# Adding x to G inside the first layer's loop, the head's relu pair by pair, its products over four column groups, and R twice in the last layer

### Which function is being tuned?

```python
h = conv1x1(concat([x, grid]), p_w, p_b)         # 32 channels
for i in range(4):
    x1 = fourier_layer(h, fw[i])                  # 24 x 12 modes kept
    x1 = relu(conv1x1(x1, w1_w[i], w1_b[i]))
    x1 = conv1x1(x1, w2_w[i], w2_b[i])
    h = h + x1
h = relu(conv1x1(h, q1_w, q1_b))                  # the head: 4 channels
h = conv1x1(h, q2_w, q2_b)                        # 1 channel
```

### Which lines change?

- The 64 transfers of x go out in layer 0, once `mix` has read the weights and four pairs have passed `modes_w1`; the weights of layer 1 are loaded after x has been used.
- GpSimd multiplies x and adds it to `G` in layer 0's loop: three pairs in each of six iterations (pairs 14 to 31, ahead of `add_g`), two in each of seven (pairs 0 to 13, after it). The 18 sign flips of layer 1's weights move into that layer's last three iterations, six in each. `add_g` waits for a further semaphore in every layer.
- In the last layer GpSimd takes the relu of each pair's part of `G` after that pair's `add_g`.
- The head's four rounds are ordered so that successive matmuls go to four column groups; three of them are put before the last `grow`.
- In the last layer odd pairs use a second copy of `R`, in `H`.

```diff
@@ sync: the 64 loads of x now ahead of layer 1's weights
-            sp.wait_ge(mix_pe, L * 9)
-            sp.wait_ge(pe_f, (L - 1) * BP + 8)
+            sp.wait_ge(mix_pe, 9)
+            sp.wait_ge(pe_f, 4)
...
+            sp.wait_ge(x_late, X_LATE)
+            sp.wait_ge(x_ahead, BP)
+            layer_fw(0)
+            layer_w12(1)
+            with sp.Fori(1, L - 2) as l:
+                layer_fw(l)
+                layer_w12(l + 1)
...
@@ tensor: end of the last layer
-            grow(n - 1, relu_of=n)
-            grow(n)
...
+            def head(j):
+
+                pe.wait_ge(T["relu_p"], 8 * j + 8)
+                own_wait()
+                for yh in range(2):
+                    for xl in range(2):
+                        for bpp in range(2):
+                            for xh in range(2):
+                                r = 64 * bpp + 32 * xh
+                                o = ps[r:r + 32, 4 + j, :].rearrange("p (h i z y) -> p h i z y", h=4, i=2, z=2)
                                 a = mm(o[:, :, :, yh, :], fo[:, yh, xl, :], g6[:, 4 * j:4 * j + 4, bpp, :, xh, xl, :],
                                        start=(xl == 0), stop=(xl == 1))
                 a.then_inc(T["h_ps"], 1)
+
+            head(0)
+            grow(n - 1, relu_of=n)
+            head(1)
+            head(2)
+            grow(n)
+            head(3)
...
@@ scalar: the last layer's relu, into R or its second copy
+            def relu_last(n, m):
+                act.wait_ge(pe_b, n + 1)
+                if m:
+                    act.wait_ge(rt_ready, 2 * n - 2)
+                dst = r_last(m).rearrange("p i g w x -> p w (i g) x")
+                for g in range(4):
+                    act.activation(dst[:, 4 * g:4 * g + 4], ps[:, g, :].rearrange("p (w a x) -> p w a x", w=4, x=2), ACT.Relu).then_inc(r_ready, 1)
...
-            act.activation(gf[:, 6144:8192], gf[:, 6144:8192], ACT.Relu).then_inc(T["relu_a"], 1)
...
@@ vector
             def add_g(n, t):
                 ve.wait_ge(pe_g, n + 1)
+                ve.wait_ge(x_ahead, t + 1)
...
-            ve.scalar_tensor_tensor(out=gf[:, c], in0=Ff[:, c], scalar=comp[:, 0:1], in1=gf[:, c], op0=ALU.mult, op1=ALU.add).then_inc(T["relu_d"], 1)
...
@@ gpsimd
+            def add_x(t, count, turn, done):
+
+                x = Ff[:, 0:BP * 256].rearrange("p (t m) -> p t m", m=256)[:, bass.ds(t, count)]
+                g = G[:].rearrange("p a b c d -> p a (b c d)")[:, bass.ds(t, count)]
+                po.tensor_tensor(x, x, comp[:, 0:1].unsqueeze(2).to_broadcast([128, count, 256]), ALU.mult).then_inc(x_mul, 1)
+                po.wait_ge(x_mul, turn)
+                po.sem_inc(waited, 1)
+                po.tensor_tensor(g, g, x, ALU.add).then_inc(done, count)
+
+            def layer_first():
+
+                po.sem_inc(x_ahead, X_LATE)
+                layer_begin(0, 32)
+                with po.Fori(0, 10) as t:
+                    zs_next(0, t)
+                po.wait_ge(load_xg, 16 * 64)
+                po.sem_inc(waited, 1)
+                with po.Fori(0, 6) as t:
+                    zs_next(0, t + 10)
+                    add_x(3 * t + X_LATE, 3, t + 1, x_ahead)
+                with po.Fori(0, 7) as t:
+                    zs_next(0, t + 16)
+                    add_x(2 * t, 2, t + 7, x_late)
+                with po.Fori(0, 4) as t:
+                    zs_next(0, t + 23)
+                po.wait_ge(load_fw, 32)
+                po.sem_inc(waited, 1)
+                with po.Fori(0, 3) as t:
+                    zs_next(0, t + 27)
+                    for u in range(6):
+                        sign_part(6 * t + u)
...
+            l = L - 1
+            layer_begin(l, 16)
+            with po.Fori(0, 2) as t:
+                zs_next(l, t)
             po.memset(Ff[:, 4 * NT:4 * NT + 768], 0.0).then_inc(T["zero"], 1)
             gf = G[:].rearrange("p a b c d -> p (a b c d)")
-            po.wait_ge(load_xg, 16 * 64)
-            for j in range(3):
-                c = slice(2048 * j, 2048 * j + 2048)
-                po.tensor_scalar(Ff[:, c], Ff[:, c], comp[:, 0:1], None, ALU.mult).then_inc(T["relu_x"], 1)
...
-                po.tensor_tensor(gf[:, c], gf[:, c], Ff[:, c], ALU.add).then_inc(T["relu_x"], 1)
...
-                po.tensor_scalar(gf[:, c], gf[:, c], 0.0, None, ALU.max).then_inc(T["relu_p"], 1)
+            for t in range(BP):
+                if t + 2 < BP - 2:
+                    zs_next(l, t + 2)
+                g = gf[:, 256 * t:256 * t + 256]
+                po.wait_ge(g_add, l * BP + t + 2)
+                po.tensor_scalar(g, g, 0.0, None, ALU.max).then_inc(T["relu_p"], 1)
```

More of the change, by code:

```diff
@@ L21 @@
 HR = 16
+X_LATE = 14
 NEG = -3.0e38
@@ L219, in program @@
         g_init = sem("g_init")
+        x_mul = sem("x_mul"); x_ahead = sem("x_ahead"); x_late = sem("x_late")
         mix_pe = sem("mix_pe")
@@ L245, in r_part, with r_last @@
             return R[:].rearrange("p i g w x -> p w (i g) x")[:, 4 * g:4 * g + 4]
+        def r_last(m):
+            return R[:] if m % 2 == 0 else H[:].rearrange("p k x t i -> p (k x t i)")[:, 0:2048].rearrange("p (i g w x) -> p i g w x", i=2, g=32, w=16)
         def zt_part(kyp):
@@ L286, in program @@
         names = ["t_load", "prep", "zero", "w_ps", "w_rdy", "eb3_rdy",
-                 "relu_x", "relu_p", "relu_d", "relu_a",
+                 "relu_p",
                  "h_ps", "h_sb", "xt_ps", "xt_sb",
@@ L337, in _ @@
                                 sp.dma_start(XG[r:r + 113:16, xh, xl], xg[u, z, xh, xl]).then_inc(load_xg, 16)
+            sp.wait_ge(x_late, X_LATE)
[5 more added lines that the diff above has]
+                layer_w12(l + 1)
+            layer_fw(L - 2)
+            sp.dma_start(w1t[:], w12[L - 1, 0, :, :]).then_inc(load_w12, 16)
             sp.wait_ge(T["zero"], 1)
@@ L595, in _ @@
             cols_inv(n, last=True)
-            grow(n - 1, relu_of=n)
-            grow(n)
-            pe.wait_ge(g_add, L * BP + 1)
             pe.wait_ge(T["prep"], 5)
             g6 = G[:].rearrange("p (h r) i (a b) y -> p h r i a b y", r=2, a=2)
[L604 to L614, removed]
+            def head(j):
[7 more added lines that the diff above has]
+                                o = ps[r:r + 32, 4 + j, :].rearrange("p (h i z y) -> p h i z y", h=4, i=2, z=2)
                                 a = mm(o[:, :, :, yh, :], fo[:, yh, xl, :], g6[:, 4 * j:4 * j + 4, bpp, :, xh, xl, :],
@@ L808, in _ @@
             zt_last_copy(n)
[L809 to L814, removed]
+            with act.Fori(0, BP // 2 - 1) as t:
+                for u in range(2):
+                    n = (L - 1) * BP + 2 * t + u
+                    v0_copy(n)
+                    zt_last_copy(n + 1)
+                    relu_last(n, 2 + u)
+            n = (L - 1) * BP + BP - 2
             v0_copy(n)
-            relu(n)
+            zt_last_copy(n + 1)
+            relu_last(n, 2)
+            v0_copy(n + 1)
+            relu_last(n + 1, 3)
             act.wait_ge(g_add, L * BP + 1)
-            gf = G[:].rearrange("p a b c d -> p (a b c d)")
-            act.wait_ge(T["relu_d"], 1)
-            act.activation(gf[:, 6144:8192], gf[:, 6144:8192], ACT.Relu).then_inc(T["relu_a"], 1)
             for j in range(4):
@@ L971, in turn_r, with turn_last @@
                 ve.transpose(RT[:, i].rearrange("p a b c d -> p (a b c d)"), R[:, i].rearrange("p a b c -> p (a b c)")).then_inc(rt_ready, 1)
+            def turn_last(n, m, i):
+                if i == 0:
+                    ve.wait_ge(r_ready, 4 * n + 4)
+                    ve.wait_ge(pe_g, n)
+                ve.transpose(RT[:, i].rearrange("p a b c d -> p (a b c d)"), r_last(m)[:, i].rearrange("p a b c -> p (a b c)")).then_inc(rt_ready, 1)
             def turn_u(n):
@@ L1044, in _ @@
             v1_copy(n + 1)
[L1045 to L1052, removed]
+            turn_last(n, 0, 0)
+            turn_last(n, 0, 1)
+            with ve.Fori(1, BP // 2) as t:
+                for u in range(2):
+                    n = l * BP + 2 * t + u
+                    v1_copy(n)
+                    add_g(n - 2, 2 * t + (u - 2))
+                    turn_last(n - 1, u - 1, 0)
+                    turn_last(n - 1, u - 1, 1)
             n = l * BP + BP - 1
             add_g(n - 1, BP - 2)
-            turn_r(n, 0)
-            turn_r(n, 1)
+            turn_last(n, 1, 0)
+            turn_last(n, 1, 1)
             add_g(n, BP - 1)
[L1060 to L1064, removed]
-            ve.scalar_tensor_tensor(out=gf[:, c], in0=Ff[:, c], scalar=comp[:, 0:1], in1=gf[:, c], op0=ALU.mult, op1=ALU.add).then_inc(T["relu_d"], 1)
             b8 = [128, 8, 64]
@@ L1263, in sign_part, with zs_next, layer_begin @@
                 po.tensor_tensor(c, c, K("sign").unsqueeze(2).to_broadcast([128, 8, C]), ALU.mult).then_inc(w_neg, 1)
-            def layer(l, load_next):
+            def zs_next(l, t):
+                po.wait_ge(pe_f, l * BP + t + 2)
+                po.sem_inc(waited, 1)
```

(35 more changed lines are left out.)

### Where does the old version spend its time?

How to read it: one execution, slowest core, us unless ns; L and a number is a source line. 1 busy time by engine, 2 the same in 40 slices (tenths; PEclk the granted TensorE clock), 3 DMA queues, 4 the chain that set the end, 5 groups by cost and what they waited for, 6 DMA issues and landing times.

```text
span 1231.6 us, 87593 instructions
## 1 busy us (share of the span) xinstructions
PE 1081.9 (88%) x40142; PEld 659.9 (54%) x40142; DVE 893.2 (73%) x1355; ACT 595.7 (48%) x1136; POOL 187.7 (15%) x227
## 2 busy tenths in 40 slices
PE   4779999999589999997699999997799995686895
PEld 2555556555445655564556555655566652353453
DVE  3738888888458888888278888886477775095497
ACT  1535555555145555553255555553577773123252
POOL 0000011111001111110000112110111119530000
PEclk9879999999989999999799999998899998796798
DMA  5000300000002100000003000000036000000001
GB/s 231 2 4 0 153 1 0 0 0 0 5 3 105 48 0 0 0 0 1 5 2 153 0 0 0 0 0 3 4 45 86 6 0 13 1 2 0 1 9 26
DMA packets 41734, 27.93 MB, mean 23 GB/s; under 512 B 39752, under 2 KB 40904, under 8 KB 41160
## 3 DMA queue, kind: packets, MB, share of 16 engines
q1 hardware_dynamic: 41672, 26.97, 7.5%
HBM read 25.92 MB, written 1.05 MB: 22 GB/s over the span
## 4 chain that ended last, share of the span: by engine, by line
PE 74%; DVE 7%; issue 6%; POOL 4%; ACT 3%; DVEq 0%; ACTq 0%; POOLq 0%
PE ps L429 10%; PE ps L505 10%; PE ps L445 10%; PE ps L464 10%; PE ps L475 9%; PE ps L492 9%; PE ps L519 4%; PE ps L538 4%; DVE RT L971 2%; PE ps L705 2%; PE ps L699 2%; ACT R L765 2%; PE ps L724 2%; POOL fws L1303 1%; POOL G L1308 1%
## 5 line engine op out<-in xcount | busy, mean ns | idle before, releaser
L765 ACT ACTIVATE R<-ps 128x512 f32<-128x512 f32 x512 | 271.1, 622 | 209.1 <-PE ps L464 184.1
L971 DVE STREAM_TRANSPOSE RT<-R 128x1024 f32<-128x1024 f32 x256 | 313.4, 1234 | 29.1 <-ACT R L765 23.5
L1259 POOL COPY Zs<-Z 128x288 f32 (+1 forms) x128 | 92.2, 721 | 755.5 <-PE ps L429 695.7
L976 DVE STREAM_TRANSPOSE UT<-ps 128x512 f32<-128x512 f32 x192 | 186.3, 1044 | 0.0
L429 PEld LDWEIGHTS ps<-w1c,Zs 64*32 64x32 f32 x12288 | 133.0, 107 | 97.0 <-issue 96.2
L445 PE MATMUL ps<-cs,Zt 64*64 64x64 f32 x8192 | 156.8, 226 | 8.7 <-issue 4.2
L445 PEld LDWEIGHTS ps<-cs,Zt 64*64 64x64 f32 x8192 | 139.0, 139 | 46.1 <-issue 41.0
L429 PE MATMUL ps<-w1c,Zs 64*32 64x64 f32 x12288 | 155.1, 229 | 9.1 <-POOL Zs L1259 7.3
L505 PE MATMUL ps<-RT,qs 128*32 128x256 f32 x2048 | 138.5, 385 | 17.2 <-ACT R L765 9.3
L464 PE MATMUL ps<-V,cs 25*64 25x512 f32 x2048 | 148.6, 626 | 2.5 <-ACT V L779 1.4
L759 ACT COPY V<-ps 128x512 f32<-128x512 f32 x192 | 105.2, 601 | 77.5 <-PE ps L445 77.5
(11 more groups left out here) (179 smaller groups left out, 918.0 us busy)
## 6 DMA issues: line engine op xcount, KB each, us to landing
fws<-in_fw SPq DMA_DIRECT2D x4, 4608.0 KB, 13.7
fws<-in_x SPq DMA_DIRECT2D x64, 64.0 KB
out<-fws SPq DMA_DIRECT2D x16, 64.0 KB, 2.1
cs<-in_const SPq DMA_DIRECT2D x1, 825.5 KB, 7.9
sm<-in_small SPq DMA_DIRECT2D x1, 435.0 KB, 5.3
fws<-in_ew SPq DMA_DIRECT2D x12, 16.0 KB, 2.1
R<-in_ew SPq DMA_DIRECT2D x1, 192.0 KB, 2.4
pbd<-in_pT SPq DMA_DIRECT2D x4, 0.4 KB
```

The lines of the kernel that those rows point to most:

```text
L765: act.activation(r_part(g), ps[:, g, :].rearrange("p (w a x) -> p w a x", w=4, x=2), ACT.Relu).then_inc(r_ready, 1)
L971: ve.transpose(RT[:, i].rearrange("p a b c d -> p (a b c d)"), R[:, i].rearrange("p a b c -> p (a b c)")).then_inc(rt_ready, 1)
L976: ve.transpose(UT[:, :, 16 * j:16 * j + 16].rearrange("p m c -> p c m"), ps[:, 6 + j, :].rearrange("p (c x) -> p c x", x=32)).then_inc(ut_ ...
L1259: po.tensor_copy(Zs[:, :, :, 0:NKX], Z[:, :, :, bass.ds(t, 1), :].rearrange("p k x a i -> p k (a i) x")).then_inc(zs_ready, 1)
```

### How long did it take before?

| what | value |
|---|---|
| time, median of 3 runs (lowest to highest) | 1229.96 us (1229.7 to 1230.84) |
| the profiled execution's own time | 1233.49 us |
| its span | 1231.6 us |
| TensorE matmul busy | 1081.9 us (88%) |
| VectorE busy | 893.2 us (73%) |
| ScalarE busy | 595.7 us (48%) |
| GpSimd busy | 187.7 us (15%) |
| mean granted TensorE clock | 0.947 |
| chain that ended last | PE 74%, DVE 7%, issue 6%, POOL 4%, ACT 3% |

### Did it help?

The kernel now needs 3.6% less time.

The changed kernel takes 1185.83 us (median of 4 runs, 1184.12 to 1189.78) against 1230.4 us beside it (1229.7 to 1232.78). The ratio is 0.9637, with a 95% interval of 0.9616 to 0.9659: 44.6 us less, between 42 and 47.

A forecast was written before the change was run, and what follows sets the result against it. The prediction took GpSimd to bound the kernel at the last layer's end. From 1229.96 us it took 35.4 (head) and 4 (loop) and added 2 (added wait, contention): 1192.6, stated as 1192.5 us, range 1184 to 1201.

The forecast's parts named there:

- The head: 35.4 us forecast: Behind the last layer's last addition to `G`: of 39.7 us to the head's end, 4.3 remain, saving 35.4 us.
- The 1.2: End of the last layer: rounds 0 to 2, put before the last `grow`, delay it by about 1.2 us.
- The last layer's loop: 4 us forecast: R twice removes the 0.32 us wait ahead of `grow` where that cycle sets the pace: 4 us saved over the loop.
- Layer 0: 2 us forecast: Price in layer 0: x's additions fit beside the copy of `Zs`; 2 us lost to `add_g`'s added wait and contention.
- The extra wait in `add_g`: In `add_g`: the added wait, together with contention, costs 2 us.
- The way to a slower kernel that I had named: Layer 0's 13 iterations: GpSimd's additions or late x load hold back `Zs`, 42 us, ending at 1234; chance of slower 0.03.

### Why was the prediction right, and which sizes were off?

The main cause is GpSimd's serial work at the end of the last layer. Before, GpSimd multiplied x, added it and took the relu in three blocks (5.4 + 4.6 + 5.4 us each) that began after its last `Zs` copy; it was busy 47.96 of 49 us there, and the head ended 39.8 us after the last addition to `G`. In the changed kernel that stretch is 3.07 us. With that work left where it was, and only R twice and the new order of the head's matmuls added, the kernel took 1220.48 us, 11 less than the kernel before beside it; with x added in layer 0, the relu taken pair by pair and three head rounds moved forward as well, 1185.83. So about 34 of the 44.6 us need these moves. The direction, the place and the mechanism were forecast.

**The head: 35.4 us forecast, 36.7 measured.** The forecast let the 39.7 us between the last addition to `G` and the head's end shrink to 4.3: a pair's relu (0.7), the last round (2.1), latencies (0.3), and 1.2 by which the three rounds put ahead delay the last `grow`. The first three came out near: the relu took 0.86 us, the round 1.97, and 3.07 lie between the last addition and the head's end, against 3.1. The 1.2 belongs to the loop's stretch, and no such delay shows there: from the last `Zs` copy to the last addition the changed kernel takes 16.8 us, the kernel with R twice and all rounds at the end 17.9, the kernel before 18.1. In the latter two the last `grow` follows an idle time of 2.9 us and takes 1.94 us at a granted clock of 0.50; in the changed kernel the rounds fill that time, and it takes 1.05 us at a clock of 1.00. No run moves these rounds alone. The other parts of the term were needed: with x added early but the relu in blocks of eight pairs, the kernel took 1198.23 us, about 11 more; with the head's matmuls in the old order, 1196.5 us, about 10 more. In the old order the three early rounds held the last addition up by 6.3 us more, and the last round added 2.6.

The Trainium skill, in "TensorEngine Tiling (Array Packing)", section "Tiling Modes", Key Properties, says that tiles operate independently and can run weight loads and matmuls in parallel. The trace agrees: at a granted clock of 1.00 in both kernels, the last round took 4.57 us with the matmuls of a column group one after the other and 1.93 with successive ones in different groups, 2.4 times less.

**The last layer's loop: 4 us forecast, 8.7 measured.** This is the term that was mis-sized. The forecast counted R twice alone: it takes away the 0.32 us ahead of `grow`, but only where the cycle over R sets the pace, as TensorE was busy 53.82 of 56 us in the loop's first half. That reading of the kernel before was right. Its chain that ended last ran through TensorE and ScalarE's `Zt` copies while x's transfers ran, at 4.77 us a pair (start us, us, what; L429 is `modes_w1`, L445 `rows_inv`, L505 `grow`):

```profile
928.85 1.37 PE ps L429 x72
930.24 0.90 ACT Zt L775 x2
...
931.28 1.16 PE ps L445 x64
...
932.52 1.07 PE ps L505 x16
```

and through the cycle over R (transposes, relu, `grow`, addition) only behind them, from 957 us on, at 4.73 or 4.74:

```profile
990.65 0.19 DVE G L986
...
992.15 1.21 DVE RT L971
993.39 0.61 ACT R L765
...
994.14 1.10 PE ps L505 x16
```

R twice came out near its 4 us: with it, and x still loaded in that loop, the loop took 159.62 us instead of 164.34, 4.7 less. What the forecast put at nothing is that the 64 transfers leave this loop. The fullness that it read was that of a TensorE that runs slower beside them: with R twice and x still loaded there, a pair took 4.62 us while the transfers ran and 4.37 behind them, in the same loop. With both changes the loop took 155.63 us, another 4.0 less. The transfers' leaving gains nothing alone: with R once again and all else changed, the kernel took 1196.84 us, its last loop 164.80, the chain ran through the cycle over R all along, at 4.78 us a pair, and TensorE was busy 52.47 of 56 us in that stretch. So in the first half two costs hid each other, and it took both changes to bring it to 4.37. Against the kernel before, the 25 pairs from the seventh `Zs` copy on gain 9.1 us and the loop's end 1.4 us; the pairs ahead of them take 1.8 us longer, as in every kernel here with R twice, and why is not shown.

**Layer 0: 2 us forecast, 2.4 measured.** The size is right, the reason only in part. The additions cost nothing that can be seen: beside them a pair takes 7.2 to 7.3 us, as in the kernel before, and GpSimd still waits 3.0 us for TensorE in each iteration. The extra wait in `add_g` costs nothing visible either: layers 1 and 2 with the last `mix` take 549.55 us against 549.78. The cost lies where the transfers run: 7.4 to 7.8 us a pair, against 7.2 to 7.3 in the same iterations of the kernel before, 2.2 us over six pairs. Layer 0 as a whole took 264.9 to 266.9 us in the four profiled kernels with x in it and 263.3 and 263.9 in the two without. The way to a slower kernel that I had named, GpSimd or a late load holding `Zs` back, did not come about: TensorE waits for `Zs` four times in the whole kernel, 7.3 us in all, as before.

The sum: I was 6.7 us too high, 1192.5 against 1185.83. By the profiled executions 43.6 us were gained and 37.4 forecast, 6.2 less: 4.7 of that are the loop, 1.3 the head, 1.3 the start and 0.2 layers 1 and 2; layer 0 and the stages behind the head take 0.4 and 0.9 of it back. The start and the stages behind the head, which the change does not touch, differ by as much among the profiled executions of the six kernels, so of this only the loop's part is clearly a miss of the forecast.

### What carries over to other kernels?

When an engine with a low busy share ends the chain with a serial stretch, look for what of that work has its inputs long before; x was an input of the whole kernel and `G` a sum, so its addition could go anywhere, and 3.3 us of it fitted beside a loop of 7.3 us on an engine that idled there. A small wait in front of the busiest engine, repeated at the same size in every pass, can mark a cycle that sets the pace of the loop: walk the cycle (here relu, `grow`, addition, transposes over one buffer) and see in which passes the chain runs through it. Where an engine looks too full for the cycle to matter, ask whether the change itself takes away what fills it: here the transfers left the loop, and R twice then paid in all passes. What is taken off the end of one stage can pay again in the clock: the last `grow`, behind an idle time of 2.9 us, took 1.94 us at a granted clock of 0.50, and 1.05 at 1.00 once head rounds filled that time.

### What did the runs show of the hardware?

**Transfers in small pieces beside a full TensorE.** While the 64 transfers of x run (4.20 MB in 33,280 packets, 126 bytes each), TensorE's loop is slower by up to 0.5 us a pair, in layer 0 of the changed kernel (DMA share 0.69) and in the last loop of the kernel with R twice and x still loaded there (0.57). In layer 0 a matmul's mean is the same beside them and after them (225 ns for `modes_w1`, 228 for `rows_fwd`), and the waits recorded for TensorE are 1.0 us in 46 beside them and 0.7 after. But single groups are longer, and not always the same ones. From TensorE's timeline in layer 0 of the changed kernel, beside the transfers:

```profile
125.37 1.34 PE L502 MATMUL ps<-cs,UT 32*64 32x48 f32 x96
...
130.55 1.46 PE L439 MATMUL ps<-w1c,Zs 64*32 64x64 f32 x96
...
133.02 1.21 PE L502 MATMUL ps<-cs,UT 32*64 32x48 f32 x96
...
138.24 1.20 PE L439 MATMUL ps<-w1c,Zs 64*32 64x64 f32 x96
```

and after them, with GpSimd's additions running:

```profile
162.45 1.21 PE L502 MATMUL ps<-cs,UT 32*64 32x48 f32 x96
...
167.57 1.17 PE L439 MATMUL ps<-w1c,Zs 64*32 64x64 f32 x96
```

What holds these groups up is not shown, and no run here separates it. The Trainium skill, in "SBUF — State Buffer", section "Who interferes with whom", says that transfers do not contend with a compute engine. The trace does not decide whether that holds here: it shows the slowing, 7.4 to 7.8 us a pair beside the transfers against 7.2 to 7.3 without, but not through what.

**The clock behind a wait.** A head round that began after TensorE had idled 8.38 us in the kernel before ran at a granted clock of 0.50, the lower level of 1.2 GHz, in 1063 to 1067 us, and at 1.00 in 1067 to 1073. In the changed kernel the last round follows an idle time of 1.56 us, and the clock was 1.00 in 1018 to 1033. In the kernel with the relu in blocks of eight pairs, a round behind an idle time of 3.11 us took 3.27 us, with a mean granted clock of 0.66 in 1023 to 1028, where one without a wait took 1.91. So part of the gain in the head and in the loop's end is the clock that was kept.
